# A decoder layer: the last feed-forward's weights split later, through four buffers, with new orders of work

**Profiler page.** How to read it: one execution, slowest core, us unless ns; L and a number is a source line. 1 busy time by engine, 2 the same in 40 slices (tenths; PEclk the granted TensorE clock), 3 DMA queues, 4 the chain that set the end, 5 groups by cost and what they waited for, 6 DMA issues and landing times. The chain is left out here.

```text
span 2288.5 us, 64515 instructions
## 1 busy us (share of the span) xinstructions
PE 2140.6 (94%) x21461; PEld 1926.0 (84%) x21461; DVE 1903.9 (83%) x3807; ACT 1567.6 (68%) x4395; POOL 1292.8 (56%) x1663
## 2 busy tenths in 40 slices
PE   2479999999999999999999999999999949999997
PEld 1368888999999999999899989998999938999996
DVE  3789999888998888888889888988987526888886
ACT  4666777776777767776677777767677417777775
POOL 1344556555555565566555655555555424777777
PEclk7679999999999999999999999999999979999999
DMA  8974558566566655555456656555652024444440
GB/s 201 145 151 75 88 85 170 89 89 87 88 87 91 100 99 83 83 83 83 83 83 87 90 91 87 87 86 86 89 87 48 18 84 166 141 140 142 157 146 22
DMA packets 442355, 228.48 MB, mean 100 GB/s; under 512 B 296046, under 2 KB 418416, under 8 KB 437232
## 3 DMA queue, kind: packets, MB, share of 16 engines
q1 hardware_dynamic: 428208, 196.25, 49.2%
q0 software_dynamic: 6432, 16.92, 2.5%
q10 hardware_dynamic: 7584, 13.63, 2.2%
HBM read 162.31 MB, written 65.20 MB: 99 GB/s over the span
## 5 line engine op out<-in xcount | busy, mean ns | idle before, releaser
L1275 PE MATMUL outp<-weights,hTh 128*128 128x256 f16 x4096 | 734.1, 273 | 6.3 <-DVE acc L1611 1.9
L1256 PE MATMUL hid<-x1Th,weights 128*128 128x256 f16 x4096 | 696.4, 273 | 2.4 <-DVE hTl L1596 2.4
L1256 PE MATMUL hid<-x1Tl,weights 128*128 128x256 f16 x2048 | 558.9, 273 | 0.0
L1275 PE MATMUL outp<-weights,hTl 128*128 128x256 f16 x2048 | 558.4, 273 | 0.0
L1070 ACT ACTIVATE hTh<-hid 128x512 f16<-128x512 f32 x512 | 303.9, 593 | 298.7 <-PE hid L1256 284.4
L1275 PEld LDWEIGHTS outp<-weights,hTh 128*128 128x128 f16 x4096 | 400.6, 98 | 52.3 <-issue 4.8
L1256 PEld LDWEIGHTS hid<-x1Th,weights 128*128 128x128 f16 x4096 | 391.4, 98 | 45.7 <-issue 1.8
L1596 DVE SCALAR_TENSOR_TENSOR hTl<-hid,hTh 128x512 f16<-128x512 f32 x512 | 347.3, 679 | 67.1 <-ACT hTh L1070 67.1
L1053 ACT ACTIVATE prob<-prob,neg_max 128x128 f32<-128x128 f32 x1024 | 395.7, 391 | 4.3 <-DVE neg_max L1546 4.3
L881 POOL TENSOR_SCALAR gate_of<-tokT 128x128 f32<-128x128 int32 x512 | 269.0, 538 | 37.0 <-issue 17.7
L1057 ACT ACTIVATE PTh<-small 128x512 f16<-128x512 f32 x256 | 152.0, 594 | 177.4 <-PE small L1221 177.2
(11 more groups left out here) (198 smaller groups left out, 4428.5 us busy)
## 6 DMA issues: line engine op xcount, KB each, us to landing
qkT<-qk_scratch SPq DMA_DIRECT2D x384, 128.0 KB
weights<-w_pairs SPq DMA_DIRECT2D x35, 1024.0 KB, 4.8
...
```

Source lines behind the costliest of these rows:

```text
L1256: mm = pe.matmul(hid[n % 2][:, c * T:(c + 1) * T], pin(w, k, first), x1T[v][:, k, :], start=(m == 0), stop=(m == len(terms) - 1))
L1275: mm = pe.matmul(outp[n % 2][:, 0:D], hT[w][:, e % 2, c, j * P:(j + 1) * P], second("pout", v, e * C1 + c), start=(m == 0), stop=(m == len ...
```

**Starting point.**

| | before |
|---|---|
| median time | 2285.03 us |
| profiled execution, its time | 2290.26 us |
| its span | 2288.5 us |
| TensorE (PE) busy | 2140.6 us, 94% |
| VectorE (DVE) busy | 1903.9 us, 83% |
| ScalarE (ACT) busy | 1567.6 us, 68% |
| GpSimd (POOL) busy | 1292.8 us, 56% |
| DMA | 228.48 MB, mean 100 GB/s |

**Reference program.**

```python
def attn(x):                       # 16 heads, causal
    qkv = x @ qkv_kernel + qkv_bias
    q, k, v = split(qkv.reshape(b, 16, s, -1), 3)
    return softmax(q @ k.T * scale + mask) @ v
def xattn(x, weights, ensembles):  # 8 experts of 512, gates summed from two inputs
    h = relu(einsum('edi,bsi->bsed', proj_in, x))
    o = einsum('eid,bsed->bsei', proj_out, h)
    return einsum('bsei,bse->bsi', o, gate(weights, ensembles))
def ffn(x):                        # each token goes to one of 4 experts of 1024
    e = argmax(x @ W_router)
    y = gelu(x @ W1[e] + b1[e]) @ Wo + bo + x
    return layernorm(y, gamma, beta)
x = layernorm(x + attn(x)); x = layernorm(x + xattn(x, ctx, itok)); x = layernorm(x + ffn(x))
```

**Patch.** Chunks 16 to 25 are no longer loaded while the pipeline fills. SyncE loads them in iterations 1 to 4 for their largest values alone (`load`, `top`), and again in iterations 6 to 9 (`load2`), when the scales are known, for the two parts. Four places are used in turn, two for f32 values and two for pairs; the pairs of each w1 chunk are stored to DRAM as they come. The late scales are made at step 6 instead of step 1. The scales of x are spread to all partitions once instead of twice, with the product that reads them split in two. v is stored to DRAM by two works, one for each sequence. All lists of pieces and places of the single works are new.

```diff
 ORDER = {                                  # all five lists are new
     "PE": [
-        ("scores", 1, 1, 1), ("x1_T", 0, 0, 0), ("P_T", 0, 2, 1), ("output", 0, 12, -1), ("output", 0, 13, -1),
...
+        ("hidden", 0, 10, -1), ("hidden", 0, 11, -1), ("output", 0, 8, -1), ("output", 0, 9, -1),
...
     "SP": [
-        ("x_load", 0, 0, 4), ("qk_in", 0, 0, 2), ("gather_out", 0, 0, 1), ("v_in", 0, 0, 2), ("gather_out", 1, 0, 1),
-        ("gather_in", 0, 0, 1), ("residual", 0, 0, 1), ("gather_in", 1, 0, 1), ("gate_load", 0, 0, 2),
-        ("x_down_out", 0, 0, 4), ("qk_out", 0, 0, 3), ("v_out", 0, 0, 3), ("x_down_in", 0, 0, 4),
+        ("gather_in", 1, 0, 0), ("v_out", 1, 0, 2), ("v_out", 0, 0, 2), ("x_down_out", 0, 0, 3), ("qk_out", 0, 0, 2),
+        ("x_down_in", 0, 0, 3), ("x_load", 0, 0, 4), ("v_in", 0, 0, 2), ("gate_load", 0, 0, 1), ("qk_in", 0, 0, 2),
+        ("gather_out", 0, 0, 1), ("gather_in", 0, 0, 1), ("gather_out", 1, 0, 1), ("residual", 0, 0, 1),
 ONCE = {
     "PE": {
-        (-4, 46): [("wq_redt", 0), ("wq_reduce", 0)],
-        (-3, 23): [("redt", 0)],
-        (-3, 30): [("reduce", 0)],
-        (1, 17): [("redt", 1), ("reduce", 1)],
+        (-14, 13): [("wq_redt", 0)],
+        (-12, 12): [("wq_reduce", 0)],
+        (-3, 8): [("redt", 0)],
+        (-3, 9): [("reduce", 0)],
+        (6, 32): [("redt", 1), ("reduce", 1)],
     "ACT": {
...
-        (-2, 19): [("load", 16), ("load", 17)],
-        (-1, 2): [("load", 18)],
...
-        (0, 6): [("load", 25)],
...
-        (1, 27): [("whi", 16)],
...
-        (3, 27): [("whi", 25)],
+        (6, 11): [("whi", 16)],
...
+        (9, 0): [("whi", 25)],
     "DVE": {
...
-        (-2, 69): [("top", 16)],
...
-        (1, 28): [("top", 25)],
-        (1, 30): [("red", 1)],
+        (1, 38): [("top", 16)],
...
+        (4, 47): [("top", 25)],
+        (5, 62): [("red", 1)],
+        (6, 55): [("part", 1), ("scale", 1)],
     "SP": {
-        (-4, 0): [("wq_load", 0), ("wq_load", 1)],
-        (-3, 0): [("const_load", 0)],
-        (-3, 9): [("const_load", 1)],
-        (4, 0): [("store_w1", 0)],
+        (-15, 10): [("wq_load", 0)],
+        (-10, 3): [("wq_load", 1)],
+        (-4, 7): [("const_load", 0)],
+        (0, 7): [("const_load", 1)],
+        (1, 0): [("load", 16)],
...
+        (4, 7): [("load", 25)],
+        (6, 7): [("load2", 16)],
+        (6, 11): [("load2", 17), ("load2", 18), ("store", 16)],
...
+        (9, 3): [("store", 23)],
+EARLY = len(WCHUNKS) - WPARTS["w1"] - WPARTS["wo"]
+HALVES = EARLY
+VALUES = EARLY + 2
+LATE_SCALE = 6
         def chunk_pair(m, part):
-            return weights[:, m, part, :]
+            home = HALVES + m % 2 if WCHUNKS[m][0] == "w1" else m
+            return weights[:, home, part, :]
         def chunk_values(m):
-            if m + 2 < len(WCHUNKS):
-                return weights[:, m + 2, :, :].rearrange("p a n -> p (a n)").bitcast(F32)
-            return last_values[m + 2 - len(WCHUNKS)]
+            home = m + 2 if m < EARLY else VALUES + m % 2
+            return weights[:, home, :, :].rearrange("p a n -> p (a n)").bitcast(F32)
+            def load_weights(m, again):                        # on SyncE
+                if again:
+                    sp.wait_ge(top_reduced, 2)
+                    wait(sp, chunk_lo, m - 1 if m >= EARLY + 2 else 0)
+                elif m >= EARLY + 2:
+                    sp.wait_ge(tops_found, FOUND.index(m - 2) + 1)
+                src = chunk_dram(*WCHUNKS[m])
+                to = chunk_values(m)
+                to = to if len(src.shape) == 2 else to.rearrange("p (c n) -> p c n", n=src.shape[-1])
+                sp.dma_start(to, src).then_inc(chunk_loaded[m], 16)
+            def store_w1(m):
+                n = WCHUNKS[m][1]
+                sp.wait_ge(chunk_lo, m + 1)
+                sp.dma_start(w1_dram[n // DK, :, n % DK * 2 * WCHUNK:(n % DK + 1) * 2 * WCHUNK],
+                             weights[:, HALVES + m % 2, :, :].rearrange("p a n -> p (a n)")).then_inc(w1_stored[m % 2], 16)
-                            for b in range(DK):
-                                sp.dma_start(x_down_r[:, b, :],
-                                             x_down_dram.rearrange("j p -> (j p)").partition_broadcast(P)).then_inc(x_down_spread, 16)
+                            sp.dma_start(x_down_r[:, :],
+                                         x_down_dram.rearrange("j p -> (j p)").partition_broadcast(P)).then_inc(x_down_spread, 16)
                         if name == "v_out":
-                            wait(sp, v_biased, (s + 1) * TILES)
+                            wait(sp, v_biased, s * TILES + j + 1)
...
-            sp.wait_ge(w1_stored, 16 * E2)
+            for b in range(2):
+                sp.wait_ge(w1_stored[b], 16 * WPARTS["w1"] // 2)
...
                 if name == "redt" and part == 1:
-                    pe.wait_ge(o_summed, OUTPUTS)
+                    pe.wait_ge(o_summed, LATE_SCALE * OUTPUTS)
...
                 if name == "qk":
-                    dve.tensor_tensor(qk32[:, 2 * n:2 * n + 2, :].rearrange("p b (j h t) -> p (b j) h t", j=TILES, h=HEADS),
-                                      small_of(key)[:, :].rearrange("p (b t h) -> p b h t", b=2 * TILES, h=HEADS),
-                                      x_down_r[:, :, :].rearrange("p b (j t h) -> p (b j) h t", j=TILES, h=HEADS),
-                                      ALU.mult).then_inc(qk_scaled, 1)
+                    for b in range(DK):
+                        scaled = dve.tensor_tensor(qk32[:, 2 * n + b, :].rearrange("p (j h t) -> p j h t", j=TILES, h=HEADS),
+                                                   small_of(key)[:, b * T:(b + 1) * T].rearrange("p (j t h) -> p j h t", j=TILES, h=HEADS),
+                                                   x_down_r[:, :].rearrange("p (j t h) -> p j h t", j=TILES, h=HEADS), ALU.mult)
+                    scaled.then_inc(qk_scaled, 1)
```

More of the change, by code:

```diff
@@ L60 @@
-        ("PV", 0, 0, 2), ("hidden", 0, 14, 0), ("rank", 0, 0, -1), ("hidden", 0, 15, 0),
+        ("hidden", 0, 10, -1), ("hidden", 0, 11, -1), ("output", 0, 8, -1), ("output", 0, 9, -1),
+        ("hidden", 0, 12, -1), ("P_T", 0, 0, 1), ("output", 0, 10, -1), ("P_T", 0, 1, 1), ("hidden", 0, 13, -1),
+        ("scores", 1, 0, 1), ("output", 0, 11, -1), ("rank", 0, 0, -2), ("hidden", 0, 14, -1), ("hidden", 0, 15, -1),
+        ("x1_T", 0, 0, 0), ("output", 0, 12, -1), ("v", 0, 0, 3), ("output", 0, 13, -1), ("hidden", 0, 0, 0),
@@ new lines @@
+        ("PV", 0, 0, 1), ("scores", 1, 1, 1), ("P_T", 0, 2, 1), ("hidden", 0, 1, 0), ("output", 0, 14, -1),
+        ("output", 0, 15, -1), ("qk", 0, 0, 3), ("P_T", 0, 3, 1), ("hidden", 0, 2, 0), ("hidden", 0, 3, 0),
+        ("qk", 0, 1, 3), ("output", 0, 0, 0), ("PV", 0, 1, 1), ("output", 0, 1, 0), ("P_T", 1, 0, 1),
+        ("hidden", 0, 4, 0), ("hidden", 0, 5, 0), ("P_T", 1, 1, 1), ("output", 0, 2, 0), ("output", 0, 3, 0),
+        ("hidden", 0, 6, 0), ("PV", 1, 0, 1), ("P_T", 1, 2, 1), ("hidden", 0, 7, 0), ("P_T", 1, 3, 1),
@@ L61 @@
+        ("output", 0, 4, 0), ("hidden", 0, 8, 0), ("PV", 1, 1, 1), ("scores", 0, 0, 2), ("output", 0, 5, 0),
+        ("hidden", 0, 9, 0), ("x_T", 0, 0, 4), ("output", 0, 6, 0), ("output", 0, 7, 0), ("scores", 0, 1, 2),
     ],
     "ACT": [
-        ("exp", 1, 1, 1), ("P_T", 1, 0, 1), ("P_T", 1, 1, 1), ("hidden", 0, 2, 0), ("exp", 1, 2, 1),
-        ("hidden", 0, 3, 0), ("exp", 1, 3, 1), ("x2_norm", 0, 0, -1), ("hidden", 0, 4, 0), ("hi", 0, 0, 3),
-        ("hidden", 0, 5, 0), ("logits", 0, 0, -1), ("P_T", 1, 2, 1), ("hidden", 0, 6, 0), ("P_T", 1, 3, 1),
@@ L66 @@
[L66 to L70, removed]
@@ L71 @@
-        ("hidden", 0, 15, 0), ("P_T", 0, 3, 2), ("exp", 1, 0, 2), ("hidden", 0, 0, 1), ("hidden", 0, 1, 1),
+        ("P_T", 0, 2, 1), ("hidden", 0, 0, 0), ("hidden", 0, 1, 0), ("P_T", 0, 3, 1), ("exp", 1, 0, 1),
+        ("hidden", 0, 2, 0), ("exp", 1, 1, 1), ("hidden", 0, 3, 0), ("x2_norm", 0, 0, -1), ("hi", 0, 0, 3),
+        ("P_T", 1, 0, 1), ("hidden", 0, 4, 0), ("hidden", 0, 5, 0), ("P_T", 1, 1, 1), ("exp", 1, 2, 1),
+        ("exp", 1, 3, 1), ("hidden", 0, 6, 0), ("P_T", 1, 2, 1), ("mid", 0, 0, 3), ("hidden", 0, 7, 0),
@@ new lines @@
+        ("P_T", 1, 3, 1), ("q_turn", 0, 0, 2), ("logits", 0, 0, -1), ("v_hi", 0, 0, 2), ("q_turn", 0, 1, 2),
+        ("hidden", 0, 8, 0), ("hidden", 0, 9, 0), ("x_T", 0, 0, 4), ("logits", 1, 0, -1), ("hidden", 0, 10, 0),
+        ("hidden", 0, 11, 0), ("q_turn", 1, 0, 2), ("exp", 0, 0, 2), ("exp", 0, 1, 2), ("P_T", 0, 0, 2),
+        ("hidden", 0, 12, 0), ("v_mid", 0, 0, 2), ("hidden", 0, 13, 0), ("P_T", 0, 1, 2), ("q_turn", 1, 1, 2),
+        ("hidden", 0, 14, 0), ("hidden", 0, 15, 0), ("x1_T", 0, 0, 1), ("exp", 0, 2, 2), ("exp", 0, 3, 2),
@@ L72 @@
     ],
     "DVE": [
[L74 to L88, removed]
@@ L89 @@
-        ("output", 0, 8, 0), ("hidden", 0, 11, 0), ("mask", 1, 0, 2), ("x1_stats", 0, 0, 1), ("output", 0, 9, 0),
```

(211 more changed lines are left out.)

27 lines of the change are left out of this document (removed).

**Outcome.** The edit hardly moved the run time (-0.4%).

The kernel after takes 2275.68 us, median of 6 runs (2273.08 to 2276.99), against 2285.11 us before (2281.2 to 2285.87): ratio 0.996, with a 95% interval of 0.9947 to 0.9972; 9.4 us or 0.4% less. The traced execution after took 2273.08 us (span 2271.3), the quickest of its six, and the traced one before 2290.26, slower than its median.

The account below looks back on a forecast made before the run. It took the filling to be bound by transfers and by VectorE and DMA round-trip chains: about 11 us from transfers, 3 from maxima, 6 from the wait, against 2 of new stops, 18 less: 2267 us, 2248 to 2286 in 8 of 10 cases.

Parts of the forecast that it names:

- the ten transfers' DMA time: Filling, 60 to 140 us: taking ten w1 and wo transfers out frees an estimated 19 us, about 11 on the path.
- the bound of the whole stretch: Filling, 60 to 140 us: bound by transfers (DMA engines 0.88 to 0.97 busy) and VectorE and DMA round-trip chains, not matmuls.
- the chunks' maxima on VectorE: Filling: the ten chunks' early maxima leave a busy VectorE, saving about 3 us, a guess.
- TensorE's wait of 8.2 us for a maximum: Late scales' chain: the maximum now comes half a step ahead of the transposition, so the wait nearly goes, about 6 us.
- a short stop at the scales: Late scales: a short stop of TensorE stays there; no size of its own given.
- about 2 us of new stops: Steps 1 to 9: second loads and stores by chunk under a full TensorE cost about 2 us.
- A new order has nothing to gain: Middle of the run: TensorE is busy 399.38 of 400 us, so a new order can only lose.
- The way to the other side: 32 steps: new order or SyncE weight transfers starve TensorE by 1 us each, ending near 2299 us; slower given 0.15.

**Why the prediction had the way right and half the size.**

The prediction was 18 us less, ending at 2267 us, and 9.4 were measured. The main cause of the 9.4 us is that the work for the last feed-forward's ten weight chunks left the filling of the pipeline, under lists made for that. With all their transfers and work left out, the kernel before took 2273.37 us in place of 2285.68, 12.3 less; the kernel after took 2270.24 in place of 2275.68, 5.4 less. So the ten chunks cost 12.3 us where they stood and 5.4 where they stand now, a gain of 6.9. The other 3.1 us, between the two kernels without late weights, belong to the new lists, the single spread of x's scales, v's two works and the later chain of the scales (a maximum, a transposition and a spread between TensorE and VectorE, moved from step 1 to step 6) together; these were not taken apart. The two make 10.0 and not 9.4, since the kernel before took 2285.68 us beside these runs and 2285.11 beside the kernel after.

Two limits go with this. Neither part is sharp: an estimate from the scatter of the runs puts the 6.9 between 1 and 10 us and the 3.1 between 1 and 7. And the split holds with the new lists in place. In the old lists the same move of the weights made the kernel 20.1 us slower (2305.79 us), and counted that way round the new lists would gain 30.1. So the move and lists made for it gain together; that the move gains in any lists is not shown, and in one it was false.

- Of the ten transfers' DMA time, estimated at 19 us, the prediction put about 11 on the path: wrong in size. With only these transfers left out, the kernel before gained 4.2 us (ratio 0.9985, 0.9974 to 0.9995), and with the work on the chunks left out as well the transfers were worth 6.1. DMA engines that are 0.9 busy were taken for the bound of the whole stretch. The queue's packets did fall, from 24.9% to 12.2% of 200 us.
- For the chunks' maxima on VectorE it counted about 3 us, a guess: too small, and only a part of the work. With the transfers kept and the work on VectorE and ScalarE left out, the kernel gained 6.4 us, and with the transfers left out as well the work was worth 8.1. The price is paid after the filling more than in it: step 0 to step 4 took 226.5 us before, 226.8 without the transfers, and 218.7 without the work. There VectorE is busy without a gap from 180 to 200 us, and each maximum of about 1.2 us or low part of 1.27 us delays the parts that free TensorE's banks.
- TensorE's wait of 8.2 us for a maximum was taken for the late scales' and should nearly go, worth 6 us: wrong, a misread row. The line that it waits for reduces the first 16 chunks, so it is the early scales' wait, which the change does not touch; after it is 8.4 us. The kernel's source at the row's line number would have told.
- Against the gain it set a short stop at the scales and about 2 us of new stops in all: too small, though for another reason than the scales. Their chain was there before, in step 1, and stopped TensorE for 2.5 us; at step 6 it stops it for 2.86 us, with the granted clock at 0.50 for 3.4 us behind it. With the chain left out as well (in the kernel after without late weights) step 6 took 53.8 us in place of 58.9, though the median fell by 2.7 us only, 2270.24 to 2267.59. What the 2 us had too low is the late weights, which still cost 5.4 us under a full TensorE and raise VectorE from 146.67 to 160.15 us of 168.
- "A new order has nothing to gain" was said of the middle and holds there, where TensorE had 399.38 of 400 us and has 399.84. The sum left out what an order can gain in the filling: step 4 starts at 350.0 and 340.5 us in the two kernels without late weights. Some 3 us of that lead of 9.5 are only the chain of the scales, which the old lists have paid by then (in a step 1 of 56.9 us, against 53.8) and the new ones have not. Behind the chain at step 6 the lead is 4.7 (511.6 and 506.9), and the medians differ by 3.1.
- The way to the other side, weight transfers in SyncE's queue starving TensorE, did not happen in the kernel after, but it exists: with the new way of the weights put into the old lists, ScalarE waited 19.0 us for second loads, TensorE 19.4 us behind it, and the kernel took 2305.79 us.

So two terms that were too large (11 and 6) met two that were too small (3 for the work, nothing for the order in the filling), and the late weights' price in their new place was thought too cheap. That the sum came out within a factor of two is in part luck.

Why nine numbers can take 2.11 us: that VectorE operation, the 3 x 3 product in the chain of the scales, began 0.25 us after a GpSimd product of 2.35 us and ended within 0.01 us of it. In the kernel after without late weights it took 2.11 us beside the same GpSimd product, and in every trace where no long GpSimd operation ran beside it, 0.22. The Trainium skill, "SBUF — State Buffer", section "Who interferes with whom", says that a VectorE operation in a mode with two ports contends with GpSimd for a shared pair of ports, which the first to issue holds for its whole instruction while the other fully blocks, and that `tensor_scalar` can enter such a mode when its operands meet the conditions. By that rule the small operation cannot end before the large one does, and the trace agrees (464.30 and 464.29 us); in which mode it ran, no run here shows, and none moved the GpSimd operation alone. The same section of the Trainium skill also says that a `tensor_reduce` never contends on trn2, and the traces agree: the ten late maxima took 1201 to 1216 ns each, five of them with GpSimd at work beside them. The low parts, which read two operands from SBUF, took up to 3315.

Still open: where 2 to 3 us of the 5.4 that the late weights cost after are paid (by step 12 the traces of the kernels after, with and without them, lie 2.6 apart), and which of the new lists' moves shortens the filling. One wait changed places there: TensorE's 24.7 us for the scaled q and k, behind the spread of x's scales, were still 22.1 in the old lists without late weights and are 4.2 in the kernel after, where 21.9 us for x stand instead of 2.6.
